# Attention start-up: maxima transposed into the other bank, one unit ahead of the first piece, and the second half's query work moved among the first pieces

## The diff under test

TensorE writes the transposed maxima into bank 1 of `max_ps` instead of bank 0, and does the next chunk's first unit (bank 0) between the transposition of chunk 0's maxima and the first piece. VectorE's rounding of the first half's side products is no longer split around two units; its second query addition for the second half stands between the combined maxima and their placing. TensorE's side products of the second half come after the units beside the first piece instead of after the second unit. ScalarE's rounding for the second half comes after pieces 0 and 1, GpSimd's after piece 1.

```diff
--- before.py
+++ after.py
@@ -83,6 +83,7 @@
 STEP_PRODUCTS = STEP_ROUNDS + 2 * SQUARINGS + 1
 
 
+QUERIES_LOW_AT = 1
 LOW_SIDE_AT, SERIES_AT, OUT_WEIGHTS_AT, FIRST_STEP_AT = 3, 4, 4, 5
 STEP_AT = {FIRST_STEP_AT + k: k for k in range(STEP_PRODUCTS)}
 GATE_COLUMN_AT = FIRST_STEP_AT + STEP_PRODUCTS
@@ -353,10 +354,6 @@
             keys_low(0)
             rows_low(0)
 
-            pool.wait_ge(S["q_high_ready"], HALVES)
-            pool.wait_ge(S["rows_low_ready"], 1)
-            lower(q_hi_lo[D:P, quarters(1)], q[D:P, quarters(1)], q_hi_max[D:P, quarters(1)], "q_low_ready")
-            pool.wait_ge(S["q_low_ready"], HALVES)
             for n in range(NP):
                 cols_of = slice(0, CH - P * TILES_BEFORE[n])
                 pool.wait_ge(S["probs_ready"], n + 1)
@@ -365,6 +362,11 @@
 
                     pool.wait_ge(S["pieces_multiplied"], n - PROB_BUFS + 1)
                 lower(probs_lo[:, n % PROB_BUFS, cols_of], probs[:, n % PROB_BUFS, cols_of], probs_hi[:, n % HIGH_BUFS, cols_of], "probs_low_ready")
+                if n == QUERIES_LOW_AT:
+                    pool.wait_ge(S["q_high_ready"], HALVES)
+                    pool.wait_ge(S["probs_low_ready"], n + 1)
+                    lower(q_hi_lo[D:P, quarters(1)], q[D:P, quarters(1)], q_hi_max[D:P, quarters(1)], "q_low_ready")
+                    pool.wait_ge(S["q_low_ready"], HALVES)
                 if n in LOW_AT:
                     c, of_rows = LOW_AT[n]
                     (rows_low if of_rows else keys_low)(c)
@@ -447,11 +449,8 @@
             low_rows_high(0)
             scores_side_high(0)
             keys_high(0)
-            queries_high(1)
-            low_rows_high(1)
             rows_high(0)
             keys_high(1)
-            scores_side_high(1)
             for n in range(NP):
                 cols_of = slice(0, CH - P * TILES_BEFORE[n])
                 act.wait_ge(S["scores_ready"], n + 1)
@@ -465,6 +464,11 @@
                     act.wait_ge(S["pieces_multiplied"], n - HIGH_BUFS + 1)
                 act.activation(probs_hi[:, n % HIGH_BUFS, cols_of], scores[:, n % SCORE_BANKS, cols_of], ACT.Exp,
                                scale=D ** -0.5).then_inc(S["probs_high_ready"], 1)
+                if n == 0:
+                    queries_high(1)
+                    low_rows_high(1)
+                if n == 1:
+                    scores_side_high(1)
                 if n in HIGH_AT:
                     c, of_rows = HIGH_AT[n]
                     (rows_high if of_rows else keys_high)(c)
@@ -513,8 +517,8 @@
 
             dve.memset(pos_lo[ONES0:ONES0 + QT, :].bitcast(F32), 1.0).then_inc(S["cleared"], 1)
 
-            def queries(t):
-                for s in range(2):
+            def queries(t, banks=(0, 1)):
+                for s in banks:
                     dve.wait_ge(S["q_projected"], 2 * t + s + 1)
                     pos = query_pos[:, t * P:(t + 1) * P].rearrange("p (c w) -> p c w", w=RUN)
                     dve.tensor_tensor(of_bank(q, t, s), bank(t, s), pos.unsqueeze(1).to_broadcast([P, HB, PER_HALF * QT, RUN]),
@@ -545,10 +549,12 @@
                 dve.wait_ge(S["part_max_ready"], UNIT0[c + 1])
                 dve.tensor_reduce(max_cols[:, c, ONES0:ONES0 + QT], part_max[:, c, :, 0:c + 1], AX.X, ALU.max,
                                   negate=True).then_inc(S["max_ready"], 1)
+
+            def place_maxima(c):
                 dve.wait_ge(S["max_turned"], c + 1)
                 dve.wait_ge(S["q_low_ready"], c // PER_HALF + 1)
                 own = slice(ONES0, ONES0 + QT)
-                dve.tensor_tensor(q_hi_max[own, c], max_ps[own, 0, 0:P].unsqueeze(1).to_broadcast([QT, QT, P]),
+                dve.tensor_tensor(q_hi_max[own, c], max_ps[own, 1, 0:P].unsqueeze(1).to_broadcast([QT, QT, P]),
                                   ident[own, own].unsqueeze(2).to_broadcast([QT, QT, P]), ALU.mult).then_inc(S["max_placed"], 1)
 
             def step_taken(step):
@@ -716,22 +722,23 @@
             dve.tensor_copy(q_hi_max[:, quarters(0)], q[:, quarters(0)]).then_inc(S["q_high_ready"], 1)
             queries_low(0)
 
-            scores_side_low(0, (0,))
-            queries(1)
+            scores_side_low(0)
+            queries(1, (0,))
             dve.wait_ge(S["cleared"], 4)
             dve.wait_ge(S["masks_made"], 2)
             for u in range(UNIT0[1]):
                 unit_max(u)
-                if u == 1:
-                    scores_side_low(0, (1,))
+            maxima(0)
+            queries(1, (1,))
             dve.wait_ge(S["constants_made"], MADE_ALL)
-            maxima(0)
+            place_maxima(0)
             for n in range(NP):
                 units, complete = units_beside(n)
                 for u in units:
                     unit_max(u)
                 if complete is not None:
                     maxima(complete)
+                    place_maxima(complete)
                 if n:
                     add_sums(n - 1)
                 if n == LOW_SIDE_AT:
@@ -843,14 +850,14 @@
                     pe.wait_ge(S["a_high_ready"], 2 * (c // PER_HALF + 1))
                     pe.wait_ge(S["q_beside_ready"], c // PER_HALF + 1)
                     pe.wait_ge(S["q_low_ready"], c // PER_HALF + 1)
-                    if c:
-                        pe.wait_ge(S["max_placed"], c)
+                if u == UNIT0[c] + 1 and c:
+                    pe.wait_ge(S["max_placed"], c)
                 pe.matmul(into, a_hi[:, c, r, :], xt_hi[:, ks], start=True, stop=False)
                 pe.matmul(into, q_hi_lo[:, c, r, :], pos_hi[:, ks], start=False, stop=True).then_inc(S["max_scores_ready"], 1)
 
             def turn_maxima(c):
                 pe.wait_ge(S["max_ready"], c + 1)
-                pe.transpose(max_ps[0:ONES0 + QT, 0, 0:P], max_cols[:, c, :], ident[:]).then_inc(S["max_turned"], 1)
+                pe.transpose(max_ps[0:ONES0 + QT, 1, 0:P], max_cols[:, c, :], ident[:]).then_inc(S["max_turned"], 1)
 
             def score_piece(n):
                 c, i = PIECES[n]
@@ -1014,16 +1021,19 @@
             project_queries(1)
             for u in range(UNIT0[1]):
                 unit_scores(u)
-                if u == 1:
-                    project_scores_side(1)
             turn_maxima(0)
             for n in range(NP):
+                units, complete = units_beside(n)
+                if n == 0:
+                    unit_scores(units[0])
+                    units = units[1:]
                 score_piece(n)
-                units, complete = units_beside(n)
                 for u in units:
                     unit_scores(u)
                 if complete is not None:
                     turn_maxima(complete)
+                if n == 0:
+                    project_scores_side(1)
                 if n == FIRST_STEP_AT:
                     pe.wait_ge(S["w_out_taken"], 1)
                     pe.wait_ge(S["loaded_gens"], 16)
```

## The computation

```
# x: (1, 2048, 128), 8 heads of 64, float32
q, k, v = split(x @ Wqkv.T);  q += pe;  k += pe          # sinusoidal positions
scores  = where(causal, q @ k.T / 8, -inf)
out     = (softmax(scores) @ v) @ Wo.T
x = layernorm(x + out)
# block 2: xn = layernorm(x) * g + b
# dense: gelu(xn @ aw1 + ab1) @ aw2 + ab2
# experts: top 2 of 6, then four rotations expm(gens[i])
# gate = sigmoid([dense, experts] @ gc_w + gc_b)
x = layernorm(x + (x + dense * (1 - gate) + experts * gate))
```

## Where the time went without the edit

| | before |
|---|---|
| median of 3 runs | 151.72 us (151.71 to 151.84) |
| the profiled execution: time / span of its slowest core | 151.76 us / 150.0 us |
| spans of the 8 cores | 148.8 to 150.0 us |
| PE busy | 135.9 us (91%) |
| DVE busy | 110.4 us (74%) |
| ACT busy | 71.3 us (48%) |
| POOL busy | 70.3 us (47%) |
| the chain that ended last | PE 80%, DVE 14%, issue 4% |
| PE busy in 12 to 14, 14 to 16, 16 to 18, 18 to 20, 20 to 22, 22 to 24 us | 1.72, 1.84, 0.99, 1.59, 2.00, 1.29 us |
| PE busy in 40 to 80, 80 to 130 us | 39.65, 50.00 us |
| granted clock up to 130 us, 130 to 150 us | 1.00, 0.93 |

### One profiled run, no edit

One profiled execution on the slowest core, in us unless ns is written; L12 is line 12 of the kernel. 1 busy time (PEld: TensorE's weight loads), 2 busy tenths in 40 slices (PEclk: granted clock), 3 DMA queues, 4 the chain that ended last, 5 costly groups with the idle time before them and its releaser, 6 DMA issues.

```text
span 150.0 us, 2559 instructions; the slowest of 8 cores (148.8 to 150.0 us)
## 1 busy us (share of the span) xinstructions
PE 135.9 (91%) x836; PEld 114.5 (76%) x836; DVE 110.4 (74%) x283; ACT 71.3 (48%) x167; POOL 70.3 (47%) x68
## 2 busy tenths in 40 slices
PE   6979688999999999999999999999999999989710
PEld 2568457778888888888887899888888899789700
DVE  6189568898986848888968834879999523993983
ACT  3038842558442365453643517255653549538210
POOL 7119664838449834683744524476765450000000
PEclk9999999999999999999999999999999999999996
DMA  3989999820000000000000000000000000000001
GB/s 97 249 113 263 377 239 251 305 94 0 0 4 0 2 0 7 0 0 0 0 4 0 0 0 0 2 4 0 0 0 0 0 4 0 0 7 2 0 0 35
DMA packets 3625, 7.73 MB, mean 52 GB/s; under 512 B 790, under 2 KB 1308, under 8 KB 3612
## 3 DMA queue, kind: packets, MB, share of 16 engines
q1 hardware_dynamic: 3612, 7.57, 18.0%
HBM read 7.43 MB, written 0.13 MB: 50 GB/s over the span
## 4 chain that ended last, share of the span: by engine, by line
PE 80%; DVE 14%; issue 4%; DVEq 0%; ACT 0%
PE ps L880 6%; PE ps L870 5%; PE ps L872 5%; PE ps L873 5%; PE ps L871 5%; PE ps L848 5%; PE ps L896 5%; PE ps L893 5%; PE ps L894 5%; PE ps L967 5%; PE ps L849 4%; PE ps L949 4%; PE ps L929 3%; PE ps L814 3%; PE ps L923 2%
## 5 line engine op out<-in xcount | busy, mean ns | idle before, releaser
L336 POOL TENSOR_TENSOR probs_lo<-probs,probs_hi 128x512 fp32r<-128x512 f32 (+3 forms) x40 | 46.9, 1173 | 44.3 <-ACT probs_hi L466 38.3
L462 ACT ACTIVATE probs<-ps 128x512 f32<-128x512 f32 (+3 forms) x40 | 21.4, 536 | 52.1 <-PE ps L880 52.0
L582 DVE TENSOR_TENSOR prob_sums<-prob_sums,probs 128x512 f32<-128x512 f32 (+3 forms) x36 | 33.0, 918 | 6.0 <-ACT probs L462 5.1
L466 ACT ACTIVATE probs_hi<-ps 128x512 fp32r<-128x512 f32 (+3 forms) x40 | 21.2, 529 | 0.0
L541 DVE TENSOR_REDUCE part_max<-ps 128x1 f32<-128x512 f32 x24 | 15.5, 685 | 6.9 <-PE ps L849 6.7
L893 PE MATMUL ps<-probs_hi,xr_hi 128*128 128x512 f32 (+3 forms) x40 | 16.1, 403 | 0.0
L848 PE MATMUL ps<-xt_hi,a_hi 128*128 128x512 f32 (+3 forms) x40 | 14.7, 372 | 1.4 <-DVE part_max L541 1.1
L880 PE MATMUL ps<-q_hi_max,pos_lo 68*128 68x512 f32 (+3 forms) x40 | 15.8, 394 | 0.0
L870 PE MATMUL ps<-a_hi,xt_hi 128*128 128x512 f32 (+3 forms) x40 | 15.7, 393 | 0.0
L872 PE MATMUL ps<-a_hi,xt_lo 128*128 128x512 f32 (+3 forms) x40 | 14.6, 366 | 0.0
L896 PE MATMUL ps<-probs_lo,xr_hi 128*128 128x512 f32 (+3 forms) x40 | 14.6, 365 | 0.0
(11 more groups left out here) (174 smaller groups left out, 270.6 us busy)
## 6 DMA issues: line engine op xcount, KB each, us to landing
keys<-in_keys SPq DMA_DIRECT2D x4, 512.0 KB, 10.5
w_ffn<-in_ew SPq DMA_DIRECT2D x2, 768.0 KB, 14.2
x_rows<-in_x_rows SPq DMA_DIRECT2D x4, 256.0 KB, 11.1
query_side<-in_query_side SPq DMA_DIRECT2D x1, 512.0 KB, 5.0
w_ffn<-in_aw SPq DMA_DIRECT2D x2, 256.0 KB, 10.3
wq_rest<-in_wq_rest SPq DMA_DIRECT2D x1, 256.0 KB, 5.3
wk<-in_wk SPq DMA_DIRECT2D x1, 256.0 KB, 5.6
gens<-in_gens SPq DMA_DIRECT2D x1, 256.0 KB, 11.3
```

The source lines that it names most:

```text
L336: pool.tensor_tensor(dst, src, high, ALU.subtract).then_inc(S[signal], 1)
L582: dve.tensor_tensor(sums, sums, new, ALU.add).then_inc(S["sums_added"], 1)
```

## Timing with the edit

Run time went up by 1.2%.

The changed kernel takes 153.68 us as a median against 151.72 us before: a ratio of 1.0118, with a 95% interval of 1.0093 to 1.0143. It is slower. One of its five runs took 170.27 us, with the mean clock of two cores at 0.82 where the others had 0.97 to 0.98: it counts in the median and is left out of the ratio. The profiled execution took 153.96 us.

The account below looks back on a forecast made before the run. TensorE was taken as bound by a chain through VectorE up to the first piece, and nearly full from about 24 us. 0.70 + 0.59 - 1.09 = 0.20 us gained made 151.5 us, range 151.1 to 151.95.

Parts of the forecast that it names:

- the maxima would be transposed 0.70 us earlier: Before the first piece: one query addition fewer on VectorE ahead of the maxima brings TensorE's transposition forward 0.70 us from 17.01.
- waits for the two banks: VectorE ahead of the maxima: waiting for the two banks costs about as much as the third unit's vanished 0.49 us wait.
- The strongest case for the slower side: VectorE's first units start no earlier, transposition stays at 17.01, side products cost 1.09 - 0.59: 152.2 us; slower overall had 0.17.
- products behind the transposition keep their pace: TensorE from transposition to second piece: unit ahead, piece, two units, then side products, these taken at about 1.09 us.
- The sum: TensorE up to the second piece: 0.70 + 0.59 - 1.09 = 0.20 us gained.
- 1.09 us for the side products: TensorE behind the transposition: the moved side products cost about 1.09 us from start to start.
- 0.20 us would be gained up to the second piece: TensorE up to the second piece: earlier transposition 0.70 plus removed wait 0.59 minus side products 1.09 gains 0.20 us.
- the vanished wait of 0.59: TensorE before the unit at 20.00: the wait goes, since its predecessor's last product began at 19.18; 0.59 us come back.
- GpSimd's rounding could go behind the second piece: GpSimd's 2.39 us rounding lands behind the second piece, ahead of any use.
- what the first pieces gain or lose reaches the end: From about 24 us TensorE is nearly full and the chain runs mostly along it, so the first pieces' gain should reach the end.

## Afterwards

### Why the prediction was wrong

The main cause of the slowdown is TensorE's clock. The change takes 16 products, 1.16 us, out of the stretch in which TensorE waits for VectorE's first maxima. On six of eight cores the granted clock then goes to half (1.2 GHz) for about three to three and a half microseconds, from around the transposition on, and the second piece comes 1.3 to 1.6 us later than on the two others. With products of zeros put into the two waits, and nothing else changed, the clock stayed at 1.00 on all cores of the profiled execution and the ratio to the kernel before fell from 1.0118 to 1.0062. The second cause is GpSimd's moved rounding, which runs beside a row-sum addition of VectorE, makes it 1.17 to 1.23 us long instead of 0.55, and accounts for most of a further 0.8 us on all cores. With that rounding alone put one piece earlier the ratio was 1.0091, with both undone 1.0009 (0.9998 to 1.0020). So the zeros took 0.0056 off with the rounding in its new place and 0.0082 with it put earlier, and the rounding's place 0.0027 or 0.0053: the clock comes out larger in both orders of undoing, but the intervals are too wide to fix the shares.

**That the maxima would be transposed 0.70 us earlier, since VectorE has one query addition less ahead of them: right in size, with luck in the reason.** The transposition comes 3.24 us behind the first unit instead of 3.97, by 0.73 us. But VectorE's first maximum starts 0.59 or 0.60 us behind that unit's first product in both kernels, so the missing addition moved nothing there; the gain appears at the third unit. When the side products alone were moved in the kernel before, with both additions left ahead of the maxima, the transposition came 0.59 us sooner. So 0.59 of the 0.73 us come with the side products, which stood between the second unit and the third, and which the forecast had set off against waits for the two banks; what the addition and the undivided rounding give of the rest was not separated. The strongest case for the slower side was that VectorE's first units start no earlier and the transposition stays, which made 152.2 us. They start no earlier, and the transposition moved all the same; the time came out slower for reasons that the forecast did not have.

**That products behind the transposition keep their pace: the step that failed.** The sum took 1.09 us for the side products and the intervals of the kernel before for everything else, which holds only at the same clock: that the clock stays was taken without a reason, and its fall cost 1.3 to 1.6 us. It counted the emptied stretch as a gain for VectorE's third unit and did not ask what idling would do to TensorE. Before, TensorE waited 1.17 us ahead of the transposition, but the side products filled the stretch between the second unit and the third; after, it waits 0.40 us there and 1.05 us further on. Behind that, products followed each other by 0.42 to 0.43 us instead of 0.23, and the second piece came 8.76 to 9.06 us behind the first unit on the cores that fell, against 7.48 to 7.50 on the two that did not. The Trainium skill, "TensorE: Matmul & The Clock Gate", Part 1, says that a gate passes half of the pulses or all of them, by how busy the engine has lately been. The trace agrees: 0.50 in 18 to 20 us on the slowest core, 1.00 in 14 to 16 and in 22 to 26 us, and 1.00 from 14 to 20 us where zeros filled the waits.

**That 0.20 us would be gained up to the second piece: too high even at full clock.** On the same core 5 the second piece comes 7.48 us behind the first unit in both kernels. The transposition's 0.73 us, the vanished wait of 0.59 and the 1.09 of the side products are there, which would leave 0.23. What was undersized is the cost of joining: the unit ahead starts 0.31 us after the transposition, where the first piece had started 0.10 after it, and the side products 0.32 us after the last unit's product instead of 0.23. Even with the clock and the rounding's place both put right no gain showed: 0.20 us would be a ratio of 0.9987, outside 0.9998 to 1.0020.

**That GpSimd's rounding could go behind the second piece, since nothing needs it sooner: right on the deadline, wrong on the cost.** Nothing waited for its result. But it runs for 2.66 us, beside VectorE's row-sum addition. In the trace of the kernel before, GpSimd was idle from 25.82 to 26.96 us, the addition started at 25.77, and it took 0.55 us. With the rounding alone put one piece earlier it took 0.55 again, and on cores with the same second piece the next transposition came 0.59 us sooner. The Trainium skill, "SBUF — State Buffer", "Who interferes with whom", says that a VectorE instruction with two inputs in SBUF contends with a GpSimd instruction that reads SBUF, and that the order in which they are issued decides which of them waits. The trace agrees: the addition starts at 27.48 within the rounding and ends at 28.65, behind the rounding's end at 28.23.

**That what the first pieces gain or lose reaches the end: right.** On the two cores whose clock did not fall the second chunk's transposition comes about 0.8 us later than before, and their spans are 150.5 us against 149.4 and 149.3; on the slowest core it comes about 2.3 us later, and the span is 2.2 us longer than that of the slowest core before. On the two cores the first unit also starts 0.42 and 0.57 us later in the span than before, so these spans are only a rough match.

### What to carry to other kernels

Work that stands in another engine's shadow is not free to move: before taking it out, ask what the engine will do in the emptied stretch, and whether its clock survives the wait; a few products of zeros in the wait test that at once. When an elementwise operation of GpSimd is moved, look at what VectorE reads from SBUF at the new place, not only at when the result is needed. On several cores, compare the cores of one execution: those that kept the clock gave the price of the rest of the change for nothing.

### What the runs showed of the hardware

- With waits of 0.40 and 1.05 us and two units in between, the clock went to half on six cores of eight in one execution and not on the two others, with the same program and the same waits to 0.01 us. The kernel before, with the side products ahead of a wait of 1.17 us and another of 0.41 us three microseconds on, kept 1.00 on all eight. With the side products alone moved it fell on four of eight, with waits of 0.40 and 1.20 us. What decides between cores was not tried.
- Beside GpSimd the order of starts decided who paid. VectorE's copy that started with the rounding at 25.57 took its usual 0.42 us, and the rounding 2.66 us instead of the 2.36 to 2.40 it took where no copy started with it; a copy that started 0.29 us into an operation of GpSimd took 1.01 us, and that operation its usual 1.01.
- The unit ahead starts 0.31 us behind the transposition into the other bank, though its data were long there (0.17 us of it, in the weight load's row, with nothing that it waited for). The program has six semaphore waits ahead of this unit's products and three ahead of the first piece's, and the first unit of all, with waits of the same kind ahead and no transposition, shows 0.28 us of such idle time on the slowest core. Whether the waits or the bank cause it was not tried, and the reason stays open.
